# Router logits taken inside the second attention, half of its reciprocals taken by guess and Newton step, and the first attention's context transfer issued ahead

### What is the reference?

```python
x = x + _L0_xattn_ref(_layernorm(x), ctx_1024, ctx_1024, mask, ...)
x = x + _L0_ffn_ref(_layernorm(x), ...)
x = x + _L1_xattn_ref(_layernorm(x), ctx_1024, ctx_1024, ...)
    # scores = q k^T / sqrt(16); probs = softmax(scores, axis=1)   (over the heads)
    # attn = probs v; combined @ Wo.T + bo
x = x + _L1_ffn_ref(_layernorm(x), router_w, router_b, W1, b1, W2, b2)
    # logits = x router_w + router_b; top 2 of 8; gates = softmax(top two logits)
    # every chosen expert: relu(x W1 + b1) W2 + b2, times its gate, summed
```

### What does the change do?

In the first attention the load of the next context is issued ahead of the stores of q and k and of the weight traffic, not behind them. In the second attention every finished tile of rows is copied by ScalarE, transposed on TensorE, copied back by ScalarE, multiplied by centred router weights on TensorE, and its 8 logits are kept in SBUF. Of each pair of half units only the first keeps its reciprocal on VectorE; for the second one ScalarE takes exp(-ln(sum)) as a guess, and GpSimd refines it by one Newton step, guess * (2 - sum * guess), in three small operations. The output projection and the adding of rows move one place back in the order. `route` loses its loop of normalizing, transposing and multiplying: it scales the 256 logits of each partition by the rows' 1/deviation and adds the bias in two operations, while ScalarE normalizes the rows; the weight loads no longer wait for the small tables.

```diff
             def keep_stacks(b, par, more):
 
+                if more:
+                    sp.wait_ge(v_ready, b)
+                    load(b + 1, 1 - par)
                 q.write(sp, b, par)
                 k.write(sp, b, par)
                 store_w(b - 2)
                 load_w(b - 1)
-                if more:
-                    sp.wait_ge(v_ready, b)
-                    load(b + 1, 1 - par)
                 sp.wait_ge(s_ps, 2 * U * (b - 1))
                 q.stack(sp, b, par)
...
+            act.dma_start(wr[:, :, :], d["wr"].rearrange("(c p) e -> p c e", p=P)).then_inc(wr_in, 16)
             act.wait_ge(setup, 1)
             act.activation(rstd[:, 1, :], rstd[:, 0, :], ACT.Sqrt).then_inc(sd_ready, 1)
             act.wait_ge(misc_in, 16 * 4)
             act.wait_ge(x_ready, 3)
             act.wait_ge(zeros_ready, 1)
+            act.preload_act_table_set("natural_log_exp_and_others")
...
+            def guesses(b, i):
+
+                n = b * U + i
+                act.wait_ge(den_ready, b * N + 2 * i + 2)
+                act.activation(log_den[:, i % 2, :], den[:, (2 * i + 1) % DENS, :], ACT.Ln).then_inc(log_ready, 1)
+                act.wait_ge(log_ready, n + 1)
+                act.activation(guess[:, i % 2, :], log_den[:, i % 2, :], ACT.Exp, scale=-1.0).then_inc(guess_ready, 1)
...
+            def copy_row(j):
+
+                act.wait_ge(x_ready, 3 * j + 4)
+                if not isinstance(j, int) or j > 0:
+                    act.wait_ge(t_ps, j)
+                act.activation(row[:, :], kit.x[:, bass.ds(j, 1), :].rearrange("p t c -> p (t c)"), ACT.Copy).then_inc(row_ready, 1)
+
+            def take_xT(j):
+
+                act.wait_ge(t_ps, j + 1)
+                act.activation(xT[:, :, :], ps_a[:, 1, :].rearrange("p (c t) -> p c t", c=KC), ACT.Copy).then_inc(xT_ready, 1)
+
+            def take_logits(j):
+
+                act.wait_ge(l_ps, j + 1)
+                act.activation(kit.lg[:, bass.ds(j, 1), :], ps_a[:, 1:2, 0:E], ACT.Copy).then_inc(lg_ready, 1)
...
             def body(b, par, first, last, ahead):
                 numerators(b, 0, 0)
+                if not isinstance(b, int) or b >= 2:
+                    take_logits(2 * b - 3)
                 numerators(b, 0, 1)
+                if not first:
+                    guesses(b - 1, U - 1)
                 if ahead:
                     step_xnT(b + 2)
                 numerators(b, 1, 0)
                 if ahead:
                     q.take_part(act, b + 2, par, 0, q_ps, ps_b, bq)
+                if not first:
+                    copy_row(2 * b - 2)
                 numerators(b, 1, 1)
+                if not first:
+                    take_xT(2 * b - 2)
+                guesses(b, 0)
                 if ahead:
                     k.take_part(act, b + 2, par, 0, k_ps, ps_k, bk)
                 numerators(b, 2, 0)
                 if not first:
                     take_o(2 * b - 1)
+                    take_logits(2 * b - 2)
                 numerators(b, 2, 1)
+                guesses(b, 1)
                 if ahead:
                     take_parts(b + 2, par, 1)
                 numerators(b, 3, 0)
                 if ahead:
                     take_parts(b + 2, par, 2)
+                if not first:
+                    copy_row(2 * b - 1)
                 numerators(b, 3, 1)
+                if not first:
+                    take_xT(2 * b - 1)
+                guesses(b, 2)
                 take_o(2 * b)
                 if not last:
                     step_v(b + 1, 1 - par)
                     normalize(b + 3)
 
             batches(act, body)
+            guesses(B - 1, U - 1)
+            take_logits(2 * B - 3)
             take_o(2 * B - 1)
+            for j in (2 * B - 2, 2 * B - 1):
+                copy_row(j)
+                take_xT(j)
+                take_logits(j)
...
+            def refine(b, i):
+
+                n = b * U + i
+                slot = (2 * i + 1) % DENS
+                pool.wait_ge(guess_ready, n + 1)
+                pool.tensor_tensor(step[:, i % 2, :], den[:, slot, :], guess[:, i % 2, :], ALU.mult).then_inc(step_ready, 1)
+                pool.wait_ge(step_ready, n + 1)
+                pool.tensor_tensor(step[:, i % 2, :], twos[:, :], step[:, i % 2, :], ALU.subtract).then_inc(rest_ready, 1)
+                pool.wait_ge(rest_ready, n + 1)
+                pool.tensor_tensor(rden[:, slot, :], step[:, i % 2, :], guess[:, i % 2, :], ALU.mult).then_inc(refined, 1)
+                pool.wait_ge(refined, n + 1)
+
             def probabilities(b, i, u):
 
                 qs = slice(HQ * u, HQ * (u + 1))
                 if u == 0 and (not isinstance(b, int) or b > 0):
                     pool.wait_ge(pv_done, b * U + i - U + 1)
-                pool.wait_ge(rden_ready, b * N + 2 * i + u + 1)
+                if u == 0:
+                    pool.wait_ge(rden_ready, b * U + i + 1)
+                else:
+                    refine(b, i)
                 pool.tensor_tensor(pr[:, i, :, qs].rearrange("p h q -> p q h"), ex[:, i % 2, qs, :],
                                    rden[:, (2 * i + u) % DENS, :].unsqueeze(2).to_broadcast([P, HQ, H]), ALU.mult)\
                     .then_inc(pr_ready, 1)
...
+            dve.memset(mean_of[:, :], 1.0 / D).then_inc(wr_ready, 1)
+            dve.wait_ge(wr_mean, 1)
+            dve.tensor_tensor(wr_centred[:, :, :], wr[:, :, :], ps_a[:, 0:1, 0:E].to_broadcast([P, KC, E]), ALU.subtract)\
+                .then_inc(wr_ready, 1)
...
-                den_n, rden_n = den[:, (2 * i + u) % DENS, :], rden[:, (2 * i + u) % DENS, :]
-                dve.tensor_reduce(den_n, ex[:, i % 2, HQ * u:HQ * (u + 1), :], AX.X, ALU.add)\
+                slot = (2 * i + u) % DENS
+                dve.tensor_reduce(den[:, slot, :], ex[:, i % 2, HQ * u:HQ * (u + 1), :], AX.X, ALU.add)\
                     .then_inc(den_ready, 1)
                 if rows:
                     aggregate(*rows)
-                dve.wait_ge(den_ready, n + 1)
-                dve.reciprocal(rden_n, den_n).then_inc(rden_ready, 1)
+                if u == 0:
+                    dve.wait_ge(den_ready, n + 1)
+                    dve.reciprocal(rden[:, slot, :], den[:, slot, :]).then_inc(rden_ready, 1)
...
                     for u in range(2):
-                        rows = (b - 1, 1 - par, i // 3) if not first and (i, u) in ((1, 0), (3, 1)) else None
+                        rows = (b - 1, 1 - par, i // 3) if not first and (i, u) in ((1, 1), (3, 1)) else None
                         maxima(b, i, u, rows)
                         if i > 0:
                             denominators(b, i - 1, u, first and i < 3, rows)
                         elif not first:
                             denominators(b - 1, U - 1, u, False)
-                        if not first and (i, u) in ((0, 1), (3, 0)):
+                        if not first and (i, u) in ((1, 0), (3, 0)):
...
             def step_y(j):
                 pe.wait_ge(oT_ready, j + 1)
+                if not isinstance(j, int) or j > 0:
+                    pe.wait_ge(lg_ready, j)
+                else:
+                    pe.wait_ge(wr_ready, 2)
...
+            def turn_row(j):
+
+                pe.wait_ge(row_ready, j + 1)
+                for c in range(KC):
+                    last = pe.transpose(ps_a[:, 1, P * c:P * (c + 1)], row[:, P * c:P * (c + 1)], kit.ident[:, :])
+                last.then_inc(t_ps, 1)
+
+            def logits(j):
+
+                pe.wait_ge(xT_ready, j + 1)
+                for c in range(KC):
+                    last = pe.matmul(ps_a[:, 1, 0:E], xT[:, c, :], wr_centred[:, c, :], start=c == 0, stop=c == KC - 1)
+                last.then_inc(l_ps, 1)
+
+            pe.wait_ge(wr_in, 16)
+            pe.wait_ge(wr_ready, 1)
+            for c in range(KC):
+                last = pe.matmul(ps_a[:, 0, 0:E], mean_of[:, :], wr[:, c, :], start=c == 0, stop=c == KC - 1)
+            last.then_inc(wr_mean, 1)
...
             def body(b, par, first, last, ahead):
                 shift(b, 0, 0)
                 scores(b, 0, 1, par)
+                if not isinstance(b, int) or b >= 2:
+                    logits(2 * b - 3)
                 if ahead:
                     if first:
                         pe.wait_ge(q.parted, 2)
                     else:
                         pe.wait_ge(v_ready, b + 1)
                     step_xnT(b + 2)
-                if not first:
-                    pe.wait_ge(x_ready, 6 * b - 5)
-                    step_y(2 * b - 2)
                 shift(b, 0, 1)
                 scores(b, 1, 0, par)
                 if not first:
                     values(b - 1, 2, 1 - par)
+                    pe.wait_ge(x_ready, 6 * b - 5)
+                    step_y(2 * b - 2)
                 shift(b, 1, 0)
                 scores(b, 1, 1, par)
                 if ahead:
                 shift(b, 1, 1)
                 scores(b, 2, 0, par)
                 if not first:
```

(149 more changed lines are left out.)

32 lines of the change are left out of this document (8 added, 24 removed).

### What does the profiler show before the change?

One profiled execution on the slowest core, in us unless ns is written; L12 is line 12 of the kernel. 1 busy time (PEld: TensorE's weight loads), 2 busy tenths in 40 slices (PEclk: granted clock), 3 DMA queues, 4 the chain that ended last, 5 costly groups with the idle time before them and its releaser, 6 DMA issues. The chain is left out here.

```text
span 1673.1 us, 38353 instructions
## 1 busy us (share of the span) xinstructions
PE 1400.7 (84%) x12961; PEld 1175.0 (70%) x12990; DVE 1196.8 (72%) x2886; ACT 898.8 (54%) x1879; POOL 1088.8 (65%) x826
## 2 busy tenths in 40 slices
PE   2789999999868866888888887574999999999996
PEld 2567767777646644666656665474999999999996
DVE  3568888787948853999999999558555555565553
ACT  1667777777733325565665663220455565555553
POOL 4777878787525522777777677204777777777774
PEclk9899999999979987999999998658999999999998
DMA  6666766767510016545445443391777777777774
GB/s 212 153 163 168 172 200 148 208 159 188 158 57 0 0 44 120 116 106 119 115 106 124 109 101 69 110 405 36 205 220 216 208 218 205 215 217 201 220 210 111
DMA packets 115612, 255.60 MB, mean 153 GB/s; under 512 B 14880, under 2 KB 74528, under 8 KB 109280
## 3 DMA queue, kind: packets, MB, share of 16 engines
q1 hardware_dynamic: 74832, 151.32, 34.9%
q0 software_dynamic: 37440, 102.26, 22.3%
q10 hardware_dynamic: 3280, 1.25, 0.3%
HBM read 193.70 MB, written 61.08 MB: 152 GB/s over the span
## 5 line engine op out<-in xcount | busy, mean ns | idle before, releaser
L1153 POOL TENSOR_TENSOR c_pr<-c_ex,c_rden 128x1024 f32<-128x1024 f32 x128 | 253.2, 1980 | 129.2 <-DVE c_rden L1206 105.9
L2001 PE MATMUL e_ps_y<-e_w_high,e_hT 128*128 128x256 f32 x1248 | 231.8, 285 | 12.0 <-DMA e_w_low<-weights_low,low_at 11.6
L1985 PE MATMUL e_ps_h<-e_rowsT,e_w_high 128*128 128x256 f32 x1248 | 238.3, 284 | 1.9 <-DMA e_w_low<-weights_low,low_at 1.9
L1818 ACT ACTIVATE e_h<-e_ps_h,e_b_now 128x256 f32<-128x256 f32 x312 | 129.6, 466 | 168.9 <-PE e_ps_h L1985 150.4
L333 ACT ACTIVATE a_pr<-a_masked,a_nmx 128x256 f32<-128x256 f32 x512 | 216.9, 498 | 2.8 <-DVE a_nmx L484 2.8
L1876 POOL DMA_INDIRECT e_w_low<-weights_low,low_at x156 | 164.5, 1055 | 59.2 <-issue 35.7
L2001 PEld LDWEIGHTS e_ps_y<-e_w_high,e_hT 128*128 128x128 f32 x1248 | 191.0, 189 | 16.6 <-issue 16.1
L1985 PEld LDWEIGHTS e_ps_h<-e_rowsT,e_w_high 128*128 128x128 f32 x1248 | 200.6, 192 | 2.5 <-issue 2.5
L484 DVE CUSTOM_DVE_ANT_0 a_masked<-a_ps_s,a_mask_f 128x256 f32<-128x256 f32 x512 | 186.2, 420 | 7.8 <-PE a_ps_s L648 4.1
L1922 DVE TENSOR_TENSOR e_hT<-e_h,e_hT 128x512 fp32r<-128x512 f32 x156 | 108.4, 695 | 110.4 <-ACT e_hT L1826 108.3
L1187 DVE TENSOR_REDUCE c_mxb<-c_ps_s 128x64 bf16<-128x1024 f32 x128 | 153.2, 1197 | 47.6 <-PE c_ps_s L1307 43.8
(11 more groups left out here) (224 smaller groups left out, 3145.0 us busy)
## 6 DMA issues: line engine op xcount, KB each, us to landing
a_w_whole<-in_w SPq DMA_DIRECT2D x16, 1024.0 KB, 7.5
weights_low<-a_w_low SPq DMA_DIRECT2D x16, 1024.0 KB, 5.6
w<-in_w SPq DMA_DIRECT2D x8, 2048.0 KB, 22.5
a_k_stacked<-k_parts SPq DMA_DIRECT2D x96, 128.0 KB, 10.9
c_k_stacked<-k_parts SPq DMA_DIRECT2D x96, 128.0 KB, 4.5
k_parts<-a_k_parts SPq DMA_DIRECT2D x16, 384.0 KB, 2.6
q_parts<-a_q_parts SPq DMA_DIRECT2D x16, 384.0 KB, 2.4
a_q_stacked<-q_parts SPq DMA_DIRECT2D x16, 384.0 KB, 9.3
```

What stands on the lines that cost most here:

```text
L1153: pool.tensor_tensor(pr[:, i, :, qs].rearrange("p h q -> p q h"), ex[:, i % 2, qs, :], rden[:, (2 * i + u) % DENS, :].unsqueeze(2).to_broa ...
L1818: last = act.activation(h[:, p % 2, i, :], ps_h[:, f, :], ACT.Relu, bias=b1[:, f:f + 1])
L1985: last = pe.matmul(ps_h[:, f, :], w1_pair((w_high, w_low)[a], p)[:, c, P * (f % 2):P * (f % 2 + 1)], rowsT[b][:, c, :], start=c == 0 and ( ...
L2001: last = pe.matmul(ps_y[:, t, :], hT[a][:, p % 2, i, P * t:P * (t + 1)], w2_pair((w_high, w_low)[b], p)[:, i, :], start=p == 0 and t == 0 ...
```

### How fast was the old version?

| what | value |
|---|---|
| time, median of 3 runs | 1669.93 us (1665.07 to 1673.42) |
| the profiled execution | 1674.84 us, span 1673.1 us |
| whole span, busy share | PE 84%, DVE 72%, ACT 54%, POOL 65% |
| first attention, 200 to 400 us, busy | PE 187.19, DVE 162.75, ACT 150.32, POOL 159.74 us; TensorE clock 1.00 |
| second attention, 800 to 900 us, busy | PE 83.77, DVE 94.97, ACT 60.27, POOL 72.38 us; TensorE clock 1.00 |
| routing, 1062 to 1120 us, busy | PE 42.99, DVE 25.00, ACT 12.74, POOL 0.19 us; TensorE clock 0.50; DMA busy 0.79 |
| routing, 1120 to 1160 us, busy | PE 16.23, DVE 38.34, ACT 0.23, POOL 14.60 us; TensorE clock 0.74; DMA busy 0.34 |
| loads of the expert weights | issued from 1076.43 us; DMA engines busy until about 1131 us |

### What was expected?

The prediction took VectorE's chain to bound routing, TensorE the first attention, and three engines at 23 to 24 us a batch the second. It summed 38 + 12 + 14 - 4 = 60 us saved, 1610 us, range 1590 to 1634.

### Did it help?

Run time went down by 1.3%.

The changed kernel takes 1646.05 us (1645.58 to 1647.51, 4 runs), the kernel before 1670.11 us (1665.07 to 1673.42, 4 runs): a ratio of 0.9866, 95% interval 0.9849 to 0.9883. It is 24 us faster, where 60 were forecast, and lies outside the range.

The account below looks back on a forecast made before the run.

Parts of the forecast that it names:

- largest term: Routing: two operations of about 0.43 us replace the normalize, transpose and logits loop, counted as 38 us saved.
- the tail: End of the second attention: the last tiles' logits were counted to cost 4 us.
- The step that failed worst: First attention: TensorE, 93.6% busy, waited 18.4 us for the context; the load going ahead was counted as 12 us saved.
- the relief of VectorE: Second attention: four reciprocals of 0.553 us leave VectorE per batch, 2.2 us of 25.4; 14 us saved in all.
- GpSimd's added work: Second attention: four refinements of three operations, 0.3 to 0.4 us each, 4 to 5 us a batch, bringing GpSimd to about 23.
- the step from busy sums to a period: Second attention: TensorE, VectorE and GpSimd all come to 23 to 24 us, so 24.5 us a batch was expected.
- the chain: Routing on VectorE: the pick starts about 40 us sooner, the remaining 48.9 us stays, and the last cast ends near 1127.
- level with the chain: Routing: the loads, DMA engines busy 55 us, start up to 6 us sooner and end near 1126.
- The strongest way to the slower side: Second attention: small operations hold GpSimd 1 us each, about 30.5 us a batch, about 1706 us; slower by over 0.5%: 0.03.

### Why was the prediction wrong?

The prediction forecast 1610 us, 60 us less than before: 38 from the routing, 12 from the first attention, 14 from the second, less 4 for its tail. Measured were 24 us less, 1646 us. Its direction held and its largest term was the largest gain. One term had the wrong sign, two brought less than counted, and the tail cost a little more. Of the 33 us that separate forecast and profiled executions, 22 lie in the first attention, 9 in the routing, 7 in the second attention and 2 in its tail; the parts with a forecast of nothing gave 6 back.

**The main cause of what was gained** is the routing without its loop of normalizing, transposing and multiplying by the router weights. From the routing's first operation to the experts' first gather of rows it takes 68.4 us, and took 97.8: 29.4 us less, more than the whole gain. With the old loop and only the new reciprocals it took 98.5 us, and in every kernel without the loop 64.9 to 69.9. The other parts nearly cancel: +9.6 us in the first attention, -7.4 in the body of the second, +5.7 in its tail, and -4.2 in the experts, whose code is the same.

**The step that failed worst was the first attention.** There the context load was issued ahead of the stores and the weight transfers. The prediction saw TensorE 93.6% busy and waiting 18.4 us for the context, took TensorE for the pace, and counted 12 us from ending the wait. The wait did end, and the stage came out 9.6 us longer. With the context load alone put back behind the other transfers, the kernel took 1638.9 us, 7 us less than the changed one, and the stage was 10.3 us shorter, the wait being back at 17.5 us. What paces this stage is a ring, a closed chain of steps, in which TensorE is not the slow part: the load of the next expert weights lands, GpSimd splits them (8.5 us), then q and k (9.2 us), SyncE stores k, and only then issues the next load. One turn in the timeline of the changed kernel:

```profile
273.23 0.38 SPq L254 DMA_DIRECT2D a_w_whole<-in_w  x1
...
281.41 3.74 POOL L397 TENSOR_TENSOR a_w_high<-a_w_whole,a_zeros 128x1024 fp32r<-128x1024 f32 x2 [5.71 <-DMA a_w_whole<-in_w]
285.23 4.71 POOL L403 TENSOR_TENSOR a_w_low<-a_w_whole,a_w_high 128x1024 fp32r<-128x1024 f32 x2
...
289.91 1.03 POOL L111 TENSOR_TENSOR a_q_parts<-a_q_whole,a_zeros 128x512 bf16<-128x512 f32 x1
...
297.98 1.16 POOL L117 TENSOR_TENSOR a_k_parts<-a_k_rest,a_k_parts 128x512 bf16<-128x512 f32 x1
299.16 0.36 SPq L142 DMA_DIRECT2D k_parts<-a_k_parts  x1
...
300.37 0.39 SPq L254 DMA_DIRECT2D a_w_whole<-in_w  x1
```

From load to load these are 27.1 us with no slack: 8.2 for the load to land and be taken up, 17.7 of GpSimd, 1.2 to the next issue. The median landing of the load went from 7.5 to 8.0 us with the change, and a regular turn from 26.4 to 26.8. Ten such turns make 4 us of the loss; another 4 us were lost in the first four turns. TensorE waits 33.3 us for the rows that GpSimd normalizes, where it waited 10.9: it stands behind the ring. The stacks of q and k are now issued right behind this load, where the context load stood between them; that they share the DMA engines sooner is the likely reason, argued from the order and not isolated. That the ring is the pace was shown by cutting it: with the weights' store and load put ahead of the stores of q and k, the kernel took 1611.0 us, 35 us less than the changed one, a batch of this stage fell to 24.5 us, and TensorE rose to 197 of 200 us. The sign could be had beforehand: GpSimd's wait for the weights stood at the head of the same list of waits that gave the 18.4, once in each of 15 turns:

```profile
POOL a_w_high L397 <- DMA a_w_whole<-in_w: 91.5, 15, 10.5
```

The page "Perfetto Trace Analysis" of the Trainium skill (section "Identifying the Most-Contended Engine") advises to optimize the engine of highest occupancy first, but for TensorE it does not go by the busy time of matmuls, and looks at that of the weight loads and at the share of peak arithmetic. In this stage before the change the matmuls were 93.6% busy, their weight loads 72%, VectorE 81% and GpSimd 80%. So the 93.6% did not settle which engine was the limit, and what moved the stage was a load issued earlier for GpSimd.

**In the second attention the relief of VectorE was sized rightly and its worth was not.** Half of VectorE's reciprocals were replaced by a guess of ScalarE that GpSimd refines (a Newton step). The prediction took 2.2 us a batch from VectorE, found three engines at 23 to 24 us of work, and added a little for friction: 24.5 us a batch against 25.4. The busy times became 23.0 us for TensorE, 22.4 for VectorE and 22.0 for GpSimd, and the batch 25.24 us. GpSimd's added work, which the prediction feared, was estimated rightly (0.32 us for each small operation, within 0.3 to 0.4) and cost nothing here: with the Newton step left out GpSimd fell from 87% to 72% busy, and a batch stayed at 25.24 us. What failed was the step from busy sums to a period. Twice a batch an unbroken projection of 2 us stands on TensorE in front of the subtraction and the scores that VectorE needs next:

```profile
806.23 1.19 DVE L1267 TENSOR_REDUCE c_mxb<-c_ps_s 128x64 bf16<-128x1024 f32 x1
...
807.17 1.99 PE L1368 MATMUL c_ps_b<-c_wv,c_ctxT 128*128 128x256 f32 x8
...
809.01 0.59 PE L1401 MATMUL c_ps_s<-c_mxb,c_minus_i 128*128 128x512 bf16 x2
...
809.44 0.63 PE L1392 MATMUL c_ps_s<-c_q_stacked,c_k_stacked 96*128 96x64 bf16 x16
...
810.11 1.23 DVE L1267 TENSOR_REDUCE c_mxb<-c_ps_s 128x64 bf16<-128x1024 f32 x1 [0.97 <-PE c_ps_s L1392]
```

The maximum is ready at 807.42 us, its subtraction starts at 809.01, behind the projection, and VectorE, with a sum and a reciprocal to do in between, runs dry 0.97 us before the next scores. Before the change VectorE still had work in hand at such points: between 740 and 1040 us it waited 7.2 us for scores (0.55 us a batch), and 25.1 us after (2.17 us a batch). So the time that left VectorE turned into VectorE waiting. With half of the k and half of the v projection left out (those halves are not computed) these waits fell to 7.3 us and a batch to 23.58 us: 1.66 us for 1.9 us of TensorE's busy time, where the transposes and logits, 1.6 to 2.0 us of TensorE's busy time in short pieces elsewhere, cost only 0.2 to 0.3 us. Nor does the sum of work explain it: the kernel before with only the new reciprocals had 21.4 us of TensorE's work a batch, this one 21.0, and the same on VectorE and GpSimd, but batches of 24.92 and 23.58 us. So a block of work counts by where it stands. What breaking the blocks up without leaving work out would bring was not measured, and the last two kernels also differ in where the output projection stands. The Trainium skill says that matmuls start and complete in program order ("PSUM — Partial Sum Buffer", section "Engine vs sequencer instructions"); the subtraction, ready at 807.42 us and started when the projection ends, agrees.

Taken apart: the guess without the logits took 1663.0 us, 6 us less than the kernel before, and the logits with all reciprocals on VectorE took 1651.3, 5 us more than the changed kernel. So the guess was worth some 5 to 6 us in all (the second difference is hardly clear of the scatter, 1646.8 to 1655.6 us), and what else was gained came from the routing.

**In the routing the chain was right but for one wait that the change made itself.** The prediction took the pick, the choice of each row's two experts, to follow the two operations on the logits at once. The tables for the routing are loaded by ScalarE's queue; the weight loads of 16 MB used to wait for them and now start with them. The last table, 2 KB, landed 12.8 us after its issue and not 1.7, and the pick waited 9.3 us. The Trainium skill states that DMAs of all issuing engines run on the same 16 DMA engines and interleave ("DMA: Bandwidth & Descriptors", section "Issuing engines are not separate DMA queues"); that the table, issued by ScalarE, landed later beside SyncE's weight loads agrees with it. With the weight loads waiting for the tables again the pick started 7.3 us after the routing's first operation and not 17.8, but the stage shortened only from 68.4 to 64.9 us, as the gather then waited for the transfers, which that edit starts 5.5 us later. They ended 63.7 us after the first operation there, 1.2 us ahead of the gather, and 59.0 us after it in the changed kernel. So without the wait, and with the transfers as they are in the changed kernel, the stage would take about 60 us; this is an estimate (59.0 and 1.2), and it is what the prediction counted (97.8 less 38). It had put the transfers level with the chain, and they nearly were; it missed this term by 8.6 us, and the wait accounts for all of it.

**The tail was near:** 4 us were counted for the last tiles' logits, 5.7 measured.

The strongest way to the slower side, small operations of 1 us each on GpSimd, did not come about: they took 0.32 us.

### What carries over to other kernels?

Before a wait is counted as gain, follow the ring that the waiting engine is in and the others beside it: the busiest engine's wait for a load can be slack while a ring of one DMA, a less busy engine and one issue order sets the period, and the sign is a long wait of that other engine for its own load, once each turn. Work taken from the fullest of two engines that hand to each other only pays if the other one can deliver sooner, so look at what stands in its queue ahead of the hand-over and see whether long blocks there can be made shorter or moved. And when a big transfer is freed to start earlier, look which small transfers now travel beside it, and who waits for them.

### What did the runs show of the hardware?

A 2 KB table, the last of a row of tables on ScalarE's queue, landed in 1.7 us on otherwise idle DMA engines and in 12.8 us beside weight loads that filled them at about 400 GB/s. On GpSimd a product of 64 elements in each partition took 0.32 us, and three that follow one another by semaphores started 0.40 us apart. The first attention, in kernels with the same code for it, ended between 488.5 and 492.4 us with the context load ahead (5 kernels), and between 482.1 and 483.3 us with it behind (3 kernels). So the loss is 5 us or more in each, and the changed kernel's 9.6 us is at the upper end.
